# Order of keys, values and scores in the heads stage of a one-core attention and experts kernel

### What is the reference?

```python
def _L0_attn_b_ref(x, head_mask, qkv_w, qkv_b, fc_w, fc_b):
    qkv = jnp.einsum('nsd,ed->nse', x, qkv_w) + qkv_b
    qkv = qkv.reshape(N, S, H, 3, hd).transpose(3, 0, 2, 1, 4)
    q, k, v = (qkv[0], qkv[1], qkv[2])
    ...
    energy = jnp.einsum('nhqd,nhkd->nhqk', q, k)
    attention = jax.nn.softmax(energy / jnp.sqrt(jnp.float32(hd)), axis=-1)
    out = jnp.einsum('nhqk,nhkd->nhqd', attention, v)
    out = out.transpose(0, 2, 1, 3).reshape(N, S, H * hd)
    out = jnp.einsum('nsd,ed->nse', out, fc_w) + fc_b
    return out
```

### Which lines change?

In each half step the two keys products are issued first, then, in a first half, the values of the step before, and then the two scores. Before, score and keys of a head alternated, and the values came last. The bank 7 jobs stay behind all of them. The orders on VectorE, ScalarE and GpSimd are unchanged, and so are all operations.

```diff
                     for hh in (2 * half, 2 * half + 1):
-                        if ahead:
-                            score(i, s + LEAD, hh)
                         keys(i, s, hh)
                     if half == 0 and (s >= 1 or finish):
                         values(i, s - 1)
+                    for hh in (2 * half, 2 * half + 1):
+                        if ahead:
+                            score(i, s + LEAD, hh)
                     if at in ((5, 0), (9, 0), (13, 0)):
                         to_rows(i, s // T - 1)
```

### What did one profiled run look like?

The page is one execution under the profiler, slowest core; times in us unless marked ns, Lnnn a source line. Parts: engine busy times, 40 slices in busy tenths (PEclk is TensorE's granted clock), DMA queues, the critical chain, the costliest instruction groups (busy, mean ns, idle before and its releaser), DMA issues.

```text
span 1129.8 us, 16581 instructions
## 1 busy us (share of the span) xinstructions
PE 939.7 (83%) x4978; PEld 600.5 (53%) x4978; DVE 727.0 (64%) x1856; ACT 608.7 (54%) x1073; POOL 569.0 (50%) x679
## 2 busy tenths in 40 slices
PE   4666665589799899999999999989999997999960
PEld 2333343378688555554545455445555444888750
DVE  3766777746355677787777877776767753554552
ACT  4655554445344266666666666656666664544420
POOL 2466665227255464654857748437284412125365
PEclk9766667689899799999999999999999998999995
DMA  8970000014243000000000000001000000234352
GB/s 317 403 285 17 17 17 13 25 47 132 73 115 94 19 18 3 19 1 19 20 1 27 12 19 19 2 1 47 1 19 1 20 1 29 76 102 122 103 147 71
DMA packets 76148, 69.89 MB, mean 62 GB/s; under 512 B 8864, under 2 KB 61472, under 8 KB 75680
## 3 DMA queue, kind: packets, MB, share of 16 engines
q1 hardware_dynamic: 67008, 51.44, 14.0%
q0 software_dynamic: 8192, 16.79, 4.9%
q10 hardware_dynamic: 864, 0.60, 0.2%
HBM read 26.86 MB, written 41.94 MB: 61 GB/s over the span
## 4 chain that ended last, share of the span: by engine, by line
PE 48%; POOL 21%; DVE 13%; issue 9%; SPq 3%; DMA 3%; ACT 2%; POOLq 0%; DVEq 0%; ACTq 0%
PE banks L1493 9%; PE banks L1526 8%; POOL xs L1082 8%; PE banks L1512 6%; PE banks L1439 3%; PE banks L1291 2%; DVE mpad_odd L662 2%; DMA xin<-xs 2%; PE banks L1234 2%; PE banks L1413 2%; PE banks L1415 2%; PE banks L1414 2%; POOL ybuf L1099 2%; POOL room L1171 2%; PE banks L1425 2%
## 5 line engine op out<-in xcount | busy, mean ns | idle before, releaser
L937 ACT ACTIVATE wstage<-banks 128x1024 f32<-128x1024 f32 x256 | 261.9, 1025 | 172.4 <-PE banks L1512 168.5
L1493 PE MATMUL banks<-room 128*128 128x512 f32 x512 | 231.9, 457 | 20.8 <-DVE mpad_odd L662 13.2
L1512 PE MATMUL banks<-qpm,room 128*128 128x512 f32 x512 | 201.3, 398 | 0.0
L662 DVE TENSOR_REDUCE mpad_even<-banks 128x1 fp32r<-128x512 f32 x256 | 164.5, 684 | 50.0 <-PE banks L1493 46.8
L1171 POOL TENSOR_TENSOR room<-krow,cols 128x512 fp32r<-128x512 f32 x128 | 129.7, 1045 | 128.1 <-ACT krow L927 128.1
L662 DVE TENSOR_REDUCE mpad_odd<-banks 128x1 fp32r<-128x512 f32 x256 | 164.6, 683 | 37.2 <-PE banks L1493 34.2
L1099 POOL DMA_INDIRECT ybuf<-ys,yslots x128 | 121.9, 952 | 104.7 <-DMA ys<-yrow 51.1
L1493 PEld LDWEIGHTS banks<-room 128*128 128x128 f32 x512 | 99.0, 194 | 114.8 <-DVE mpad_odd L662 44.1
L1082 POOL DMA_INDIRECT xs<-xn_ff,slots x112 | 110.1, 983 | 73.9 <-issue 56.4
L1526 PE MATMUL banks<-wstage 128*32 128x512 f32 x1024 | 136.4, 605 | 4.3 <-ACT wstage L937 4.3
L631 DVE TENSOR_TENSOR prod<-banks,gel 128x512 f32<-128x512 f32 x84 | 57.9, 689 | 97.6 <-ACT gel L900 96.9
(11 more groups left out here) (184 smaller groups left out, 1592.4 us busy)
## 6 DMA issues: line engine op xcount, KB each, us to landing
xs<-yrow SPq DMA_DIRECT2D x9, 2048.0 KB, 13.9
xin<-xs SPq DMA_DIRECT2D x168, 64.0 KB
ys<-yrow SPq DMA_DIRECT2D x42, 256.0 KB
res<-in_x SPq DMA_DIRECT2D x8, 256.0 KB, 5.9
wstage<-in_wgate SPq DMA_DIRECT2D x1, 2048.0 KB, 9.9
ybuf<-ys,yslots POOLq DMA_INDIRECT x128
out<-res SPq DMA_DIRECT2D x8, 256.0 KB, 3.3
xs<-xn_ff,slots POOLq DMA_INDIRECT x112, 2.2
```

Source lines behind the costliest of these rows:

```text
L662: dve.tensor_reduce(mpad[group % 2][:, at % T, hh, ONE:ONE + 1], bank[hh % 2][:, :], AX.X, ALU.max, negate=True).then_inc(m["sc_max"], 1)
L937: act_e.activation(eb[:, n % EBUFS, :], banks[:, two:two + 2, :].rearrange("p a s -> p (a s)"), ACT.Exp, scale=SCALE_B).then_inc(m["st_exp ...
L1493: pe.matmul(bank[hh % 2][:, :], qp[:, g, t * P:(t + 1) * P], kp[:, hh, g, :], start=True, stop=True).then_inc(m["sc_ps"], 1)
L1512: last = pe.matmul(bank[KEY_BANKS[pair] + hh % 2][:, :], kp[:, hh, g, t * P:(t + 1) * P], qpm[:, g % 2, :], start=True, stop=True)
```

### How fast was the old version?

| | |
|---|---|
| median of 3 runs | 1132.72 us |
| the profiled execution: its time / its span | 1131.56 us / 1129.8 us |
| TensorE (PE) busy | 939.7 us, 83% |
| VectorE (DVE) busy | 727.0 us, 64% |
| ScalarE (ACT) busy | 608.7 us, 54% |
| GpSimd (POOL) busy | 569.0 us, 50% |
| chain that ended last, by engine | PE 48%, POOL 21%, DVE 13%, issue 9% |
| 500 to 550 us (heads): PE / DVE / ACT busy | 48.09 / 37.20 / 32.13 us, PE clock 1.00 |

### What did the forecast say?

In the heads stage neither TensorE nor VectorE was taken as full; in-order TensorE waits for VectorE's reductions. A loss of 0.92 us per batch over 8 batches, 7 us, gave 1140 us, range 1113 to 1160.

### What happened to the run time?

New time over old: 1.023, so slower.

The changed kernel took 1156.87 us (median of 4 runs, 1152.89 to 1162.92), the kernel before 1132.95 us (1125.35 to 1134.34): a ratio of 1.023, 95% interval 1.0166 to 1.0294. It is 24 us slower. The profiled execution has a span of 1151.1 us, 21 us more than that of before.

A forecast was written before the change was run, and what follows sets the result against it.

The forecast's parts named there:

- the round trip: Heads stage: a score bank is free again after 1.18 us; waiting per step without other work goes from 0.46 to 0.69 us.
- the sum per batch: Heads stage: losses of 2.07 and 0.23 us less a gain of 1.38 us, 0.92 us lost per batch.
- the nine steps with bank 7 work behind both halves: Heads stage, 9 of 16 steps: bank 7 work fills waits in either order, so no difference.
- steps with bank 7 work behind the first half alone: Heads stage, three of 16 steps: bank 7 work fills the wait after the change, 0.46 us gained each.
- the exponential holds nothing in either order: Heads stage: the exponential, 1.02 us, makes nothing wait before or after the change.
- bank 7's readers queue behind fresh reductions: Heads stage: VectorE's reads of bank 7 results stand behind two reductions; at most a few us, partly offset by earlier exponentials.
- The rival of the forecast: Heads stage: keys and values ahead hide VectorE's lateness, half of 61 us regained, about 1102 us; over 1% faster: chance 0.25.

### Why was the prediction right about the direction and short in size?

The forecast was 1140 us, 7 us more than before, with a range of 1113 to 1160; 1156.87 us, 24 us more, is inside it. The way and the kind of the loss were forecast, the size was short by a factor of more than three. That the time is still inside owes much to a range of 47 us, and slower by over 1% was the likeliest of the three outcomes by one point in a hundred only.

In what follows, a batch of the heads stage has 16 steps, and a step two halves, each with two scores, two keys products and, in the first half, the values products of the step before. Bank 7 work is any other job of TensorE that may stand at the end of a half step (transposes, projections, placing of rows). The length of a step is the time from its values products to the next ones.

**The main cause** is that TensorE, which issues in order, waits more often for VectorE's reductions, since the changed order leaves too little other work between a score and the next one in the same bank. What shows it: with every reduction cut to half its columns, so that it takes 0.42 us instead of 0.68, the two orders took 1113.05 and 1114.38 us, 1.3 us apart instead of 24; in the profiled executions the stage was 4.1 us apart instead of 26.5. Of the 3.4 us that a batch grew, 2.0 us lie in front of scores and keys products, 0.9 us in front of bank 7's jobs and 0.6 us in front of the values products, which wait for the exponential; this is the time by which each starts later than the usual spacing of matmuls allows. The last of these waits is there with halved reductions as well, so the reductions are the main cause and not the only one.

**Right in kind, a little short: the round trip and what it does to a step with little other work.** The forecast said that a score bank is free again 1.18 us after its score, that two keys alone (0.46 us) between the scores of the two halves leave 0.69 us of waiting, and that a step whose only bank 7 work is behind its second half loses 0.69 us, a step without any 0.23 us. Measured: steps 2 and 14, of the first sort, lost 0.78 and 0.82 us, and step 15, of the second, lost 0.21 us. The 1.18 us hold in the middle of a stream of matmuls. In the changed order the first score stands right behind the values products, its reduction starts later, and the round trip is 1.28 us in step 15, 1.36 in step 2 and 1.38 in step 14 (a score at 673.01 us, the next one in its bank at 674.39).

Step 8, of the first sort too, lost 0.69 us in batches 6 and 7, just as forecast. In batches 2 to 5 it gained 0.19 us, since VectorE adds up rows of another layer in steps 7 and 8 there (0.60 us of waiting for it in one such step of the kernel before). That gain did not last: step 9 lost 0.83 us in these batches and 0.31 us in the other two.

**Wrong: the sum per batch, 0.92 us; it was 3.37 us.** The step of it that failed is that the nine steps with bank 7 work behind both halves would make no difference. They lost 1.96 us together. A job was counted as filling the whole wait of its half, but many are short: the four transposes of step 10 keep TensorE for about 0.4 us, enough for the 0.46 us of the old order and too little for the 0.69 us of the new one. The difference is the one key that used to stand between two scores. With the values put back behind the scores, and keys still first, steps 3 and 12, with jobs in both halves, were 0.23 and 0.22 us longer than before, and the kernel took 1145.21 us: 15.5 us of the stage's 26.5 come with keys first and scores in a pair, the other 11.0 with the values ahead of the scores. The largest losses of the nine were in steps 9 (0.66 us) and 5 (0.43 us); the first has to do with VectorE's other work, as said, and in both a reader of bank 7 stands behind two fresh reductions.

**Wrong: that steps with bank 7 work behind the first half alone gain 0.46 us each.** Step 1 gained 0.61 us, step 11 only 0.24 us, and step 13 lost 0.35 us. In step 13 a second job of bank 7 waits until VectorE has read the first, and that reader now stands behind two fresh reductions. With that job and its reader put ahead of scores and reductions, step 13 fell from 5.74 to 4.70 us, under the 5.39 us of the kernel before.

**Missed: "the exponential holds nothing in either order".** In step 11 the scores no longer wait, and then the values are next in line before the exponential is done; the gaps in the trace ahead of the values grow by 0.26 us there and in step 13. It is a small term here, but it took half of a forecast gain. Issuing the second half as key, score, key, score made it larger, as a key held behind a waiting score delays the exponential: the kernel took 1168.1 us.

**Right in kind: bank 7's readers queue behind fresh reductions, a few us.** In steps 5, 9 and 13 together the time lost ahead of bank 7's jobs grew by 1.1 us per batch. Moving the transposes and their reader ahead of scores and reductions brought the kernel to 1152.13 us, about 5 us less, though within overlapping intervals, and its stage was only 0.9 us shorter: in step 13 the wait went, in steps 5 and 9 it moved to the scores.

**A term that was left out:** the forecast took eight batches as alike. The first grew by 5.9 us, since it has no closing jobs of an earlier batch behind its first halves. The last grew by 0.25 us only: its last six steps issue no scores, and with no next batch to prepare, steps 4 and 5 have work behind the first half alone and gained 0.61 and 0.69 us.

The rival of the forecast, that work issued ahead of the scores hides VectorE's lateness and brings 1102 us, did not come about: step 8 gained such 0.19 us in four batches, and step 9 lost more than that. Step 7 fell from 5.31 to 5.02 us for another reason. TensorE waits there until GpSimd has made the rows that it is to place, and the two scores now stand in this wait. From the timelines of batch 6, the kernel before:

```profile
777.82 0.47 PE L1483 MATMUL banks<-qh,placer 128*128 128x512 f32 x1 [1.44 <-POOL ql L1163]
```

and the changed kernel:

```profile
792.99 0.47 PE L1483 MATMUL banks<-qh,placer 128*128 128x512 f32 x1 [0.90 <-POOL ql L1163]
```

### What carries over to other kernels?

On an engine that issues in order, count the independent work between a producer and the next one that needs the same buffer, and hold it against the buffer's round trip (here 1.18 us in a stream and up to 1.38 us behind a stop, for two banks): moving the same work to the other side of the producer pair moves the wait and may open a longer one. Alternating a held product with a free one was worth one product's time, 0.23 us, in the steps that wait for a reduction; keys first and scores in a pair cost 15.5 us of the stage here, the values ahead of the scores another 11.0 us. But a free product that is issued behind a held one waits with it, and here the exponential then came late (1168.1 us against 1156.87). To find out whether an order or the partner engine sets such a loss, shorten the partner's operation in both orders and see whether the difference stays.

### What did the runs show that I had not expected?

A wait cost more than its length here. In steady flow matmuls of 512 columns follow each other after 0.23 us (663.96 to 664.19 in step 14 of the kernel before). The first one after an interruption is followed after 0.34 us (663.62 to 663.96, behind the values). So each new stop of TensorE adds about 0.1 us, which may be part of why steps 2 and 14 (work behind the second half alone) lost 0.8 us and not 0.69. What sets those 0.1 us was not tried.

Cutting a reduction from 512 to 256 columns took 39% off its time, not half (0.68 to 0.42 us), so a fixed part is paid per reduction.
